# Other lags in the first attention, one transpose for the row maxima, bank work after the transposed scores, and gate steps spread over the last layer

## The edit

First attention: the stages run in plain loops with new lags (chunks), the reduced numerator goes to PSUM, the denominator is reduced by itself, the output product moves from bank 7 to bank 6, and the sums' banks are reused only after the attention's division. GpSimd folds the weights in the middle of that stage. Weight products 0 and 1 go ahead of the routing transposes, keys and values 2 and 3 behind. Second attention: the four transposes of [128 x 1] become one of [128 x 97], with a column every 32, and the one copy of 512 values becomes four of 128; the slot of bank 7 goes behind the transposed scores. First mixture: the selection and its bias rows are padded to 128 rows. Last layer: the gate covers 6 sequences early and 2 late instead of 7 and 1, its steps are spread, sequence 7's transposes and logits come later, and the loops are written out.

```diff
@@ -32,7 +32,8 @@
 RING = 4
 EXPERT_BANKS = (4, 5, 7, 4)
 
-GATE = (slice(0, C * (B - 1)), slice(C * (B - 1), NT))
+GATE = (slice(0, C * (B - 2)), slice(C * (B - 2), NT))
+GATE_STEP = NP * (B - 2) + 4
 GATE_PARTS = (4, 6, 2, 5, 6, 7)
 GATE_LINKS = sum(GATE_PARTS)
@@ -216,10 +217,13 @@
                 steps(b)
             steps(blocks, last)
 
-        def tiles(eng, stages):
-
-            pipeline(eng, stages, C, NT, 3, 1, 4)
-
+        def chunks(eng, stages):
+
+            for p in range(NT + 6):
+                for lag, stage in stages:
+                    k = p - lag
+                    if 0 <= k < NT:
+                        stage(k, k % C, k // C)
 
         def sequences(eng, stages):
 
...
@@ -335,19 +341,22 @@
                 pool.wait_ge(s["w_hi"], k + 1)
                 pool.tensor_tensor(wloc[:, k, :], wstage[:, c, :], whic[:, k, :].bitcast(F32), ALU.subtract).then_inc(s["w_split"], 1)
 
+            def fold_out(k, c, b):
+
+                if k != NT // 2:
+                    return
+                pool.wait_ge(s["ld_w2"], 16 * 5)
+                pool.tensor_copy(fold[:, 0:1], wdt[:, 0:1])
+                pool.tensor_copy(fold[:, 1:], wq_raw[:, :, 0]).then_inc(s["m_fold"], 1)
+                pool.wait_ge(s["m_fold"], 1)
+                pool.tensor_tensor(wdt[:], wdt[:], fold[:, 0:1].broadcast_to([128, D]), ALU.subtract)
+                pool.tensor_tensor(wq_raw, wq_raw, fold[:, 1:, None].broadcast_to([128, NP, D]), ALU.subtract).then_inc(s["m_fold"], 1)
+
             for part in range(2):
                 root("s1", 1 + part, PARTS[part])
-            tiles(pool, ((1, key_values), (1, cut_low)))
...
-            tiles(pool, ((1, key_values), (1, cut_low)))
+            chunks(pool, ((2, key_values), (2, cut_low), (2, fold_out)))
...
-            tiles(act, ((4, turned_output), (1, exponentials), (1, cut_high), (0, turned_tokens)))
+            chunks(act, ((1, turned_tokens), (5, turned_output), (1, exponentials), (2, cut_high)))
...
+            act.activation(warm[:], ones[0:1, 0:1], ACT.Exp)
...
                 act.wait_ge(s["a_ql"], k + 1)
-                act.copy(q_hi[0:1, k % RING], PS[0:1, 1, :].rearrange("p (h t) -> p h t", h=2)).then_inc(s["a_mc"], 1)
+                for c in range(C):
+                    for h in range(2):
+                        row = 32 * (2 * c + h)
+                        last = act.copy(q_hi[0:1, k % RING, h, 128 * c:128 * c + 128], PS[row:row + 1, 1, 0:128])
+                last.then_inc(s["a_mc"], 1)
...
+            def gates(i):
+
+                if i == GATE_STEP + 1:
+                    gate_exp(0, 0)
+                if i == GATE_STEP + 4:
+                    gate_exp(0, 1)
+
...
-            a_steps(act, (high_queries, slot, exps, maxima, keep_values, beginning), last=NK)
-            turned3(B - 1)
-            logits3(B - 1)
+
+            a_steps(act, (high_queries, beginning, exps, slot, maxima, keep_values, gates), last=NK)
+            hidden_high(0, 0)
             tanh(1, 1)
             hidden_high(1, 1)
-            gate_exp(1, 0)
-            gate_exp(1, 1)
-            with act.Fori(1, B // 2) as i:
-                for par in range(2):
-                    tanh(2 * i + par, par)
-                    hidden_high(2 * i + par, par)
-
+            turned3(B - 1)
+            for b in range(2, B):
+                tanh(b, b % 2)
+                hidden_high(b, b % 2)
+                if b == 2:
+                    logits3(B - 1)
+                if b in (3, 4):
+                    gate_exp(1, b - 3)
...
             def sums(k, c, b):
 
                 v.wait_ge(s["s1_mul"], k + 1)
-                v.tensor_reduce(nd, mul.rearrange("p (n d) -> p n d", d=LD), AX_X, ALU.add).then_inc(s["s1_red"], 1)
+                v.tensor_reduce(den0[:], mul[:, D * LD:].rearrange("p (n d) -> p n d", d=LD), AX_X, ALU.add).then_inc(s["s1_den"], 1)
+                v.tensor_reduce(PS[:, 3 * c, 3 * D:4 * D], mul[:, 0:D * LD].rearrange("p (n d) -> p n d", d=LD), AX_X,
+                                ALU.add).then_inc(s["s1_num"], 1)
+
+            def guard(k, c, b):
+
+                v.wait_ge(s["s1_den"], 3 * k + 1)
+                v.tensor_scalar(den0[:], den0[:], EPS, None, ALU.max).then_inc(s["s1_den"], 1)
 
             def attention(k, c, b):
 
-                v.wait_ge(s["s1_red"], 3 * k + 1)
-                v.tensor_scalar(den0[:], nd[:, LH * LD:LH * LD + LH], EPS, None, ALU.max).then_inc(s["s1_red"], 1)
-                v.wait_ge(s["s1_red"], 3 * k + 2)
-                v.reciprocal(den0[:], den0[:]).then_inc(s["s1_red"], 1)
-                v.wait_ge(s["s1_red"], 3 * k + 3)
-                if from_(k, 2):
+                v.wait_ge(s["s1_den"], 3 * k + 2)
+                v.reciprocal(den0[:], den0[:]).then_inc(s["s1_den"], 1)
+                v.wait_ge(s["s1_den"], 3 * k + 3)
+                v.wait_ge(s["s1_num"], k + 1)
+                if k >= 2:
                     v.wait_ge(s["s1_oT"], k - 1)
                 v.tensor_tensor(o0[:, c, :].rearrange("p (h e) -> p e h", h=LH),
-                                nd[:, 0:LH * LD].rearrange("p (e h) -> p e h", e=LD),
+                                PS[:, 3 * c, 3 * D:4 * D].rearrange("p (e h) -> p e h", e=LD),
                                 den0[:][:, None, :].broadcast_to([128, LD, LH]), ALU.mult).then_inc(s["s1_o"], 1)
 
             def residual1(k, c, b):
                 v.wait_ge(s["s1_pr"], k + 1)
-                v.wait_ge(s["s1_exp"], upto(k + 4, NT))
-                v.tensor_tensor(X[:, k, :], X[:, k, :], PS[:, 7, 3 * D:4 * D], ALU.add).then_inc(s["s1_res"], 1)
+                v.tensor_tensor(X[:, k, :], X[:, k, :], PS[:, 6, 2 * D:3 * D], ALU.add).then_inc(s["s1_res"], 1)
 
             def statistics1(k, c, b):
-                wait_apart(v, ("s1_res", k + 1))
+                v.wait_ge(s["s1_res"], k + 1)
                 statistics(k).then_inc(s["s1_stat"], 1)
 
-            tiles(v, ((0, apply1), (3, times_queries), (3, sums), (1, features), (3, attention), (4, residual1), (4, statistics1)))
+            chunks(v, ((4, times_queries), (4, sums), (6, statistics1), (0, apply1), (4, guard), (2, features), (4, attention), (5, residual1)))
             v.wait_ge(s["s1_stat"], NT)
             moments_all(2)
 
...
                     v.wait_ge(s["a_mT"], k - 1)
-                v.tensor_reduce(negm[:, k % 2, 1, :], PS[:, 1, :].rearrange("p (h t) -> p h t", h=2), AX_X, ALU.max, negate=True)
-                v.tensor_reduce(negm[:, k % 2, 0, :], PS[:, 2, 0:S].rearrange("p (h t) -> p h t", h=2), AX_X, ALU.max,
+                v.tensor_reduce(negm[:, k % 2, 1, :, 0], PS[:, 1, :].rearrange("p (h t) -> p h t", h=2), AX_X, ALU.max, negate=True)
+                v.tensor_reduce(negm[:, k % 2, 0, :, 0], PS[:, 2, 0:S].rearrange("p (h t) -> p h t", h=2), AX_X, ALU.max,
                                 negate=True).then_inc(s["a_max"], 1)
...
-            a_steps(v, (low_queries, slot, row_max, add_heads, layers, beginning), last=NK)
+            def gates(i):
+
+                if i == GATE_STEP:
+                    v.wait_ge(s["a3_lgs"], B - 2)
+                for part, step in enumerate((0, 2, 3, 5, 6, 7)):
+                    if i == GATE_STEP + step:
+                        gate_part(0, part)
+
+            a_steps(v, (low_queries, row_max, slot, add_heads, layers, gates), last=NK)
             hidden(0, 0)
             hidden_gated(0, 0)
             add_heads(NK)
+            hidden_low(0, 0)
             moments3(B - 1)
-            hidden_low(0, 0)
-            apply3(B - 1)
-            low3(B - 1)
             def weigh(b, c, n):
 
...
-            def ffn(b, par, more=True):
-
+            for b in range(B):
+                if b == 1:
+                    low3(B - 1)
                 weigh(b, 0, 0)
-                if more:
-                    hidden(b + 1, 1 - par)
-                if from_(b, 1):
+                if b + 1 < B:
+                    hidden(b + 1, 1 - b % 2)
+                if b == 0:
+                    apply3(B - 1)
+                if b >= 1:
                     final(b - 1)
                 weigh(b, 0, 1)
-                if more:
-                    hidden_gated(b + 1, 1 - par)
+                if b + 1 < B:
+                    hidden_gated(b + 1, 1 - b % 2)
                 weigh(b, 1, 0)
-                if more:
-                    hidden_low(b + 1, 1 - par)
+                if b + 1 < B:
+                    hidden_low(b + 1, 1 - b % 2)
                 weigh(b, 1, 1)
-            ffn(0, 0)
-            v.wait_ge(s["a3_lgs"], B)
-            for part in range(len(GATE_PARTS)):
-                gate_part(1, part)
-            with v.Fori(0, B // 2 - 1) as i:
-                ffn(2 * i + 1, 1)
-                ffn(2 * i + 2, 0)
-            ffn(B - 1, 1, more=False)
+                for part in {1: (0,), 2: (1, 2), 3: (3, 4, 5)}.get(b, ()):
+                    if part == 0:
+                        v.wait_ge(s["a3_lgs"], B)
```

(140 more changed lines are left out.)

29 lines of the change are left out of this document (1 added, 28 removed).

## The program it belongs to

```python
# linear attention: 16 heads of 8; q and k = elu + 1; running sums over the 256 positions
S = S + k_t[..., :, None] * v_t[..., None, :];  z = z + k_t
num = einsum('bhde,bhd->bhe', S, q_t);  den = maximum(sum(z * q_t), EPS)
x = x + (num / den) @ w_out.T
# mixture 1: softmax gate, 2 of 8 experts, each expert takes its top 128 positions, exact gelu
x = x + scatter(gelu(xg @ W1 + b1) @ W2 + b2)
# softmax attention: 16 heads of 64, keys and values through w_kv_down and w_kv_up
x = x + softmax(causal(q @ k.T / 8)) @ v @ w_out
# mixture 2: shared part plus 2 of 8 experts, chosen inside the better of 2 groups
h = silu(a) * b;  x = x + shared + sum_e h * w_se[:, e] @ w2[e].T
```

## The kernel as it stood

| | before |
|---|---|
| measured, 3 runs | 643.58 us median (641.8 to 645.92) |
| profiled execution | 642.98 us, its span 641.3 us |
| TensorE, VectorE, ScalarE, GpSimd busy | 564.3, 435.6, 245.5, 174.8 us |
| chain that ended last | TensorE 58%, VectorE 18%, issue 12%, GpSimd 8% |
| mean granted TensorE clock | 0.931 |
| VectorE busy in 64:80, 80:96, 96:112 us | 13.88, 14.77, 15.34 of 16 |
| TensorE busy in the same slices | 12.54, 11.43, 10.82 of 16 |
| TensorE busy in 256:320 us | 63.05 of 64, granted clock 1.00 |
| plain step of the second attention | 4.89 us (line 1247 in the chain at 356.28 and 361.17) |

### Its profile

How to read it: one execution, slowest core, us unless ns; L and a number is a source line. 1 busy time by engine, 2 the same in 40 slices (tenths; PEclk the granted TensorE clock), 3 DMA queues, 4 the chain that set the end, 5 groups by cost and what they waited for, 6 DMA issues and landing times.

```text
span 641.3 us, 10282 instructions
## 1 busy us (share of the span) xinstructions
PE 564.3 (88%) x3442; PEld 468.1 (73%) x3442; DVE 435.6 (68%) x1079; ACT 245.5 (38%) x476; POOL 174.8 (27%) x250
## 2 busy tenths in 40 slices
PE   1877776689969999999999999999999998779995
PEld 0444433386748888888888888888888897668984
DVE  3699899858333757667667666676676768686673
ACT  1222222145515545545535455455455543211210
POOL 2553344231410212112111111121121111236755
PEclk9987889856569999999999999999999999899998
DMA  6300000000000000000000000000000000000000
GB/s 176 123 14 20 13 13 14 1 1 0 2 1 2 1 1 2 1 0 2 2 1 1 2 1 1 1 2 2 1 2 1 1 2 1 0 10 8 16 16 16
DMA packets 7051, 7.57 MB, mean 12 GB/s; under 512 B 1888, under 2 KB 5920, under 8 KB 7008
## 3 DMA queue, kind: packets, MB, share of 16 engines
q1 hardware_dynamic: 7008, 7.01, 3.7%
HBM read 5.96 MB, written 1.05 MB: 11 GB/s over the span
## 4 chain that ended last, share of the span: by engine, by line
PE 58%; DVE 18%; issue 12%; POOL 8%; ACT 2%; DMA 1%; DVEq 0%; SPq 0%; POOLq 0%; ACTq 0%
PE PS L1247 13%; PE PS L260 8%; PE PS L261 7%; PE PS L262 7%; PE PS L1200 4%; PE PS L1215 3%; POOL mid L396 3%; DVE X L822 3%; PE PS L1202 2%; DVE mid L661 2%; PE PS L1117 2%; PE PS L1096 2%; POOL mid L398 2%; DVE early L668 2%; PE PS L1157 2%
## 5 line engine op out<-in xcount | busy, mean ns | idle before, releaser
L379 POOL TENSOR_SCALAR_AFFINE_SELECT pT<-pT 128x256 f32<-128x256 f32 x128 | 49.0, 407 | 258.9 <-ACT pT L514 258.9
L1247 PE MATMUL PS<-U,pT 128*128 128x129 f32 x768 | 96.3, 275 | 0.0
L1247 PEld LDWEIGHTS PS<-U,pT 128*128 128x128 f32 x768 | 91.5, 193 | 0.0
L822 DVE SCALAR_TENSOR_TENSOR X<-PS,rden,X 128x128 f32<-128x128 f32 x256 | 78.1, 347 | 4.5
L794 DVE TENSOR_TENSOR q_lo<-PS,q_hi 128x512 fp32r<-128x512 f32 x64 | 44.3, 692 | 50.3 <-ACT q_hi L505 50.0
L523 ACT CAST q_hi<-PS 1x512 fp32r<-1x512 f32 x64 | 36.8, 575 | 104.6 <-PE PS L1215 104.6
L514 ACT ACTIVATE pT<-PS 128x768 f32<-128x768 f32 x64 | 51.9, 810 | 52.0 <-PE PS L262 52.0
L805 DVE TENSOR_REDUCE negm<-PS 128x2 f32<-128x512 f32 x64 | 44.2, 691 | 40.5 <-PE PS L1202 40.5
L328 POOL TENSOR_TENSOR early<-mid,early 128x1152 f32<-128x1152 f32 (+1 forms) x16 | 35.0, 2185 | 60.0 <-DVE early L655 52.9
L260 PE MATMUL PS<-q_lo,x_hi 128*128 128x512 f32 (+1 forms) x128 | 46.4, 362 | 0.7 <-ACT q_hi L523 0.7
L1200 PE MATMUL PS<-x_hi,q_hi 128*128 128x256 f32 (+1 forms) x256 | 44.7, 286 | 0.0
(11 more groups left out here) (200 smaller groups left out, 1290.3 us busy)
## 6 DMA issues: line engine op xcount, KB each, us to landing
U<-in_wraw SPq DMA_DIRECT2D x4, 512.0 KB, 5.9
wstage<-in_wcut SPq DMA_DIRECT2D x16, 104.0 KB, 2.0
X<-in_x SPq DMA_DIRECT2D x4, 256.0 KB, 3.7
out<-X SPq DMA_DIRECT2D x8, 128.0 KB, 1.9
expand<-in_c_expand SPq DMA_DIRECT2D x1, 256.0 KB, 3.4
wqkv<-in_wqkv SPq DMA_DIRECT2D x1, 192.0 KB, 3.4
w1a<-in_w SPq DMA_DIRECT2D x1, 128.0 KB, 2.5
w2a<-in_w SPq DMA_DIRECT2D x1, 128.0 KB, 2.4
```

The lines of the kernel that those rows point to most:

```text
L379: last = pool.affine_select(out=blk, in_=blk, compare_op=ALU.is_ge, fill=0.0, base=0, pattern=[[0, 2], [1, 128]], channel_multiplier=-1)
L822: last = v.scalar_tensor_tensor(out=Xb[:, b, c, :], in0=Y[:, h, c, 0:D], scalar=rden[:, k % 2, h, c, :], in1=Xb[:, b, c, :], op0=ALU.mult, ...
L1247: last = pe.matmul(Y[:, h, c, :], pT[:, k % 2, o:o + 128], u129[:, p // 2 % RING, kt, 2 * (p % 2) + h, :], start=(kt == 0), stop=(kt == c))
```

## Expected

VectorE was taken to bound the first attention, with TensorE nearly as long, and TensorE the second. Savings 17 + 17 + 3 + 1 + 7 = 45 us from 643.6, plus a few from the lags, gave 597 us, range 583 to 615.

## Measured

The kernel now needs 10.6% less time.

The changed kernel takes 574.28 us (median of 5 runs, 574.12 to 578.11), beside 643.27 us for the kernel before: a ratio of 0.8937, interval [0.8902, 0.8971], so 69 us less. The profiled execution took 574.81 us, its span is 573.0 us, its mean granted clock 0.961. The forecast of 597 us (583 to 615) had the direction and missed the size.

The account below looks back on a forecast made before the run.

Parts of the forecast that it names:

- 17 had been forecast: First attention: 20 us less in 16 tiles, minus 3 us for two more steps of filling, so 17 us less.
- the reason given: First attention: the division takes 2.19 us beside GpSimd because both read only SBUF; numerator in PSUM, about 0.4 us.
- the floor of 5.3 us: First attention: 5.3 us a tile, from VectorE's 6.6 less 1.8 plus 0.2, with TensorE then nearly as long.
- two more steps of filling: First attention: two more steps to fill cost 3 us, taken off the 20 us saved in 16 tiles.
- a reserve: First attention: the reserve of lags may give a few us more, beyond the summed 45 us.
- 20 forecast: Second attention, up to the start of the last exponential: 20 us less, 17 from the transposes and 3 from the bank work.
- The transposes: Second attention, TensorE's queue: one transpose of about 0.1 us replaces four of 0.36, 0.26 us in 64 steps, 17 us less.
- The place of the bank work: Second attention: bank work gains its wait before the transposed scores but waits after the row maxima, 3 us less in all.
- The fear of late copies: Second attention: four copies take 1.5 us, TensorE waits in 64 steps, +0.6 us each, ending at 655 us; slower 0.03.
- 1 us was forecast: Between the two attentions: folding the weights earlier frees VectorE from one shared stretch, 1 us less.
- The same work: Weight products between the two attentions: reordered, they are the same work, so 0 us.
- spreading the gate's steps: Last layer: TensorE idles 4.8 and 4.2 us by VectorE's gate chain; spread out, it gives back most, 7 us less.

## Looking back

### Why the direction was right and the size wrong

The main cause of the measured 69 us is the first attention: its tiles went from 6.58 to 4.67 us apart, and the stage ended 29.1 us earlier, for which 17 had been forecast. VectorE was nearest to full there, busy 88.86 of 97 us, and its division of the numerator by the denominator took 2.19 us in the median beside a GpSimd product, 0.39 at its shortest. That the division was long because both worked on SBUF alone was the reason given, and it was right. With the numerator put back into SBUF the changed kernel took 601.6 us and the division 2.41 us; with the numerator put into PSUM alone, in the kernel before, the kernel took 625.3 us and the division 0.39. The Trainium skill's page "SBUF — State Buffer", section "Who interferes with whom", says that a VectorE instruction with two SBUF inputs contends with a GpSimd instruction that reads SBUF, and that one with at most one SBUF input, outside the modes that use two ports, does not. The traces agree in all four kernels: 2.2 to 2.4 us in the median with both inputs in SBUF, 0.39 with one in PSUM.

The step that failed is the floor of 5.3 us set under a tile, and both of its terms were too large. For VectorE the whole spacing of the tiles, 6.6 us, was taken as work; 1.8 off and 0.2 back left 5.0. But VectorE was busy 6.03 us of the 6.58 (88.86 of 97), the rest was idle. In the changed kernel it is busy 4.31 of 4.67 us (61.77 of 67): the saving itself, 1.7 us, was close to the 1.6 reckoned. For TensorE it was reasoned that, busy 12 of 16 us, it would be nearly as long. But those 12 us were measured at a granted clock of 0.88. In the changed kernel the stage runs at 1.00, and TensorE's busy time is 58.91 us in a stretch of 67 against 71.88 in 97: per tile 4.1 us where it had been 4.9. The 3 us for two more steps of filling weren't there either: the first division starts at 24.8 us, 25.9 before.

The lags were called a reserve that may give a few us. Alone, with the numerator in SBUF, they gave 0.23 us a tile; but the PSUM numerator with the old lags stopped at 5.63 us, 12 us off the end of the stage in place of 29. Of the 0.96 us between 5.63 and 4.67 some 0.6 are VectorE's own work: with the old lags the normalization of a later tile's tokens falls beside GpSimd's product as soon as the division is short, and takes 0.94 us in the median, where it took 0.35 in the kernel before and 0.33 in the changed one. The rest is less waiting, 0.36 us of idle time a tile in place of 0.70. The new order issues the normalization ahead of the operation that releases GpSimd's product; that this order is what keeps it short is read from the code and the traces, and the lags were not changed one by one. Only both together reach 4.67.

In the second attention the sum came near (20 forecast, 21.8 measured, about 23.5 when twelve products of the last layer that moved into this stretch are counted out) by two errors that cancel, which is luck. The transposes were to give 0.26 us in each of 64 steps, 17 us. With four transposes put back into the changed kernel this stretch was 9.0 us longer and the whole 10.9 (585.2 us). A step gains 0.30 us, but only four of a sequence's eight do: a sequence is 42.18 us in place of 40.97, and the steps with outputs or transposes in the bank did not change (6.23 and 5.10 us, 6.24 and 5.12 with one transpose). There TensorE waits behind the transposes for VectorE's operation on the bank anyway, 0.36 us from transpose to product with one as with four. The place of the bank work was to give 3 us. With it alone put back the stretch was 11.5 us longer and the whole 14.5 (588.8 us). In that kernel the bank's products wait for VectorE or ScalarE at the head of a step (0.85 us for one pair of transposes), with the transposed scores queued behind them; in the changed kernel that wait falls under other products. The fear of late copies was unfounded: four take 1.07 us, within the 0.8 to 1.1 reckoned, and in the step shown they end 0.14 us ahead of need.

Between the two attentions 1 us was forecast and 6.2 came. "The same work" was right in instructions and wrong in time: the weight products ran 26 us at a granted clock of 0.54, mostly the lower level of 1.2 GHz, although TensorE was busy in 25.98 of 26 us, and 16 us at 1.00 (2.4 GHz) afterwards. The old order in the changed kernel took 574.2 us and kept 1.00, so the order is not the reason. With the numerator in PSUM alone the clock in this stretch rose to 1.00 and the stretch between the attentions shrank from 57.7 to 52.9 us, so most of the 6.2 comes without any change to this code. The kernel before had reached 1.00 just ahead of these products; TensorE then waited 1.44 us for the routing, and the clock fell to 0.50. With the PSUM numerator alone that wait was 0.71 us and the clock stayed. Whether the wait is what decides it stays open. The faster products did not give all of their 10 us: TensorE then waits 4.7 us for the end of the top-128 search, where two small VectorE operations took 2.70 and 1.34 us beside GpSimd's work, 0.28 each before.

At the end 7 us were forecast, from spreading the gate's steps, and 11.2 came, about 9.5 without the products that moved. Here too the sum came near by other means. TensorE's waits for the weighing by the gate fell from 5.5 to 2.9 us. With the gate's late steps in one place they were 6.0 us, and the kernel took 580.0 us, 5.7 longer; by the waits the spreading is worth 3.1 us, less than half of the 7, and the other 2.6 us have no source in the traces and are about as large as the uncertainty between the two whole times. What else moved had no term in the forecast: TensorE's waits for the first hidden products' gating fell from 3.4 to 1.0 us, and the 1.3 us for the last sequence's low tokens went away, and the granted clock of the last layer was 0.98 in the changed kernel's trace, 0.95 before. The clock alone makes up to 2.6 us: kernels with the same last layer took 92.0 us for it at 0.98 and 94.6 at 0.95. That part is read from the traces and was not tried alone.

### What to carry to other kernels

Before an engine's share of a stage is used as the next limit, take its idle time out, and look at the clock at which it was measured: VectorE worked 6.03 of 6.58 us, and at 0.88 TensorE looked 20% longer than it was at 1.00. When a long operation is taken off a nearly full engine, look for what comes to lie beside the other engine in its place, and for the wait that comes next; here either half alone gave 0.95 and 0.23 us a tile and both 1.91. And count a saved instruction only in those steps where its engine is what ends last; work that can wait belongs behind the products that others wait for.

### What the runs showed of the hardware that was not expected

- The same fp32 products were granted 0.54 for 26 us of unbroken TensorE work in the kernel before, and 0.98 to 1.00 in the changed kernel and in all six experiments, the old order among them.
- Not only operations with two SBUF inputs stretch beside GpSimd. A VectorE scalar operation with one SBUF tensor of 64x256 as input took 2.70 us beside GpSimd, 0.28 without, and one of 128x128 took 0.94 us in the median, 0.33 without. The Trainium skill's page "SBUF — State Buffer" says in the section "Who interferes with whom" that `tensor_scalar` can enter a mode that takes the shared pair of ports; these traces agree (2.70 and 0.94 us):

```profile
134.57 1.89 POOL L374 TENSOR_TENSOR mid<-b2a,rows 64x1024 f32<-64x1024 f32 x1
...
135.13 2.70 DVE L775 TENSOR_SCALAR selb<-rank 64x256 bf16<-64x256 f32 x1
...
136.42 2.52 POOL L365 TENSOR_TENSOR N_lo<-made,N_hi 128x512 fp32r<-128x512 f32 x2
...
137.75 1.34 DVE L776 TENSOR_SCALAR self<-rank 64x256 f32<-64x256 f32 x1
...
139.24 0.58 PE L1165 MATMUL PS<-selb,expand 64*128 64x256 bf16 x2 [4.74 <-DVE self L776]
```
